# Filling the pipeline of a local attention: two load queues, copies ahead of the bias, a later weight fold, idle products of ones

### What is the reference?

```python
x = x + _L0_conv_ref(_gn(x), w_qkv, pos_emb, w_out, b_out)      # local attention
t = _to_tokens(x)
t = t + _L1_attn_ref(_ln_t(t), W, b)                            # linear attention
t = t + _L1_ffn_ref(_ln_t(t), W, V, gamma, beta)                # recurrence
x = _from_tokens(t, x)

def _gn(v, G=32, eps=1e-5):
    g = v.reshape(B_, H_, W_, G, C_ // G)
    m = jnp.mean(g, axis=(1, 2, 4), keepdims=True)
    s = jnp.var(g, axis=(1, 2, 4), keepdims=True)
    return ((g - m) / jnp.sqrt(s + eps)).reshape(v.shape)

def _L0_conv_ref(x, w_qkv, pos_emb, w_out, b_out):              # WS 7, 4 heads of 32
    x = jnp.roll(x, (-DISP, -DISP), axis=(1, 2))
    q, k, v = to_windows(jnp.split(x @ w_qkv, 3, axis=-1))
    dots = jnp.einsum('bhwid,bhwjd->bhwij', q, k) * scale
    attn = jax.nn.softmax(dots + bias + MASK, axis=-1)
    out = jnp.einsum('bhwij,bhwjd->bhwid', attn, v)
    return jnp.roll(merge(out) @ w_out + b_out, (DISP, DISP), axis=(1, 2))

def _L1_attn_ref(x, W, b):
    q, k, v = split(x @ W.T + b)
    q, k = jax.nn.elu(q) + 1.0, jax.nn.elu(k) + 1.0
    num = jnp.einsum('bti,btij->btj', q, jnp.cumsum(jnp.einsum('bti,btj->btij', k, v), axis=1))
    den = jnp.einsum('bti,bti->bt', q, jnp.cumsum(k, axis=1))[..., None] + 1e-06
    return num / den
```

### What does the change do?

The eight first unit loads are issued alternately by SyncE and ScalarE, with `group` waited for by itself; the loads for the linear attention's weights are issued right behind the local attention's late constants. PE multiplies `ones` by `ones` 32 times into a bank that is free, before its first step. A one-element exponential is issued on ACT before its first copy. DVE measures units 8, 9 and 10 after the group variance, and for units 0 to 3 copies the values out ahead of the bias. The preparation of the linear attention's weights is cut in two: PE's column sums and DVE's copy of them out of PSUM at steps 2 and 3, and the rest on DVE at step 20.

```diff
@@ -34,7 +34,6 @@
 HALF = SEGP // 2
 TURN_UNITS = TURN // 2
 AGREE = 5e-7
-PREPARE = (1, 3)
 
 
 def at_least(eng, sem, value):
@@ -43,11 +42,11 @@
         eng.wait_ge(sem, value)
 
 
-def pipeline(step, first, last, unroll, following, join):
+def pipeline(step, first, last, unroll, following, join, prepare):
 
     for n in range(first, last):
         step(n, n % unroll)
-        if n in PREPARE or n >= join:
+        if n in prepare or n >= join:
             next(following)
     for _ in following:
         pass
@@ -140,6 +139,7 @@
         qT = sb("qT", [128, S, ROWTOK])
         kb = sb("kb", [128, S, 2, ROWTOK])
         own = sb("own", [128, 2])
+        spare = sb("spare", [1, 1])
         prob = sb("prob", [128, S, 2, PAIRS, 2, WPAD])
         peak = sb("peak", [128, S, PAIRS * HEADS])
         total = sb("total", [128, S, PAIRS * HEADS])
@@ -156,6 +156,7 @@
 
         first_consts, late_consts, dve_blank, pool_blank = (sem("wa_first_consts"), sem("wa_late_consts"), sem("wa_dve_blank"),
                                                             sem("wa_pool_blank"))
+        group_in, ones_set = sem("wa_group_in"), sem("wa_ones_set")
         bias_set, exponent_set = sem("wa_bias_set"), sem("wa_exponent_set")
         x_loaded = [sem(f"wa_x_loaded{i}") for i in range(XS)]
         t_loaded = [sem(f"wa_t_loaded{i}") for i in range(S)]
@@ -203,6 +204,7 @@
 
         run = dict(first=-AHEAD, last=NU + 6, unroll=XS)
         JOIN = NU - 3
+        FILL = 4
 
         if True:
             @block.sync
@@ -229,7 +231,7 @@
                         dst = x1[n // NWR, token:token + tiles * (q - p), :].rearrange("(a p) c -> p a c", p=q - p)
                         sp.dma_start(dst, y[p:q, k, t:t + tiles, :]).then_inc(stored[k], 16)
 
-                for n in range(NWR):
+                for n in range(0, NWR, 2):
                     load_channels(n, n)
                 sp.dma_start(shift_mask[:, :, :].rearrange("p a b -> p (a b)"), shift_mask_d).then_inc(late_consts, 16)
                 sp.dma_start(position[:, :], position_d).then_inc(late_consts, 16)
@@ -246,17 +248,21 @@
                     for k in range(S):
                         sp.wait_ge(stored[k], stores_before(NWR * (image + 1), k))
 
-                pipeline(step, **run, following=linear["sync"](sp, await_image), join=JOIN - 3)
+                pipeline(step, **run, following=linear["sync"](sp, await_image), join=JOIN - 3, prepare=(1 - AHEAD, 2 - AHEAD))
 
             @block.tensor
             def _(pe):
+                pe.wait_ge(ones_set, 1)
+                for _ in range(32):
+                    nc.tensor.matmul(b_y[:, 0:C], ones[:, :], ones[:, :], start=True, stop=True)
+
                 def group_moments(n, k):
 
                     if k % NWR != NWR - 2 or not inside(n + 2, NU):
                         return
                     m = (n + 2) // NWR
                     if m == 0:
-                        pe.wait_ge(first_consts, 64)
+                        pe.wait_ge(group_in, 16)
                     pe.wait_ge(spread_out, (m + 1) * 2)
                     if inside(n, NU):
                         pe.wait_ge(q_out, n + 1)
@@ -272,7 +278,7 @@
                 def keys(n, k):
                     if inside(n, NU):
                         if n == 0:
-                            pe.wait_ge(first_consts, 64)
+                            pe.wait_ge(first_consts, 48)
                             pe.wait_ge(pool_blank, 1)
                         pe.wait_ge(normed, n + 1)
                         at_least(pe, k_out, n)
@@ -343,6 +349,7 @@
                         return
                     if n == 0:
                         pe.wait_ge(late_consts, 64)
+                        pe.wait_ge(linear["summed_out"], 1)
                     pe.wait_ge(o_out, n + 1)
                     at_least(pe, summed, n)
                     tiles = tiles_in(k)
@@ -364,12 +371,12 @@
                     keys(n + 1, k + 1)
                 released = dict(u=(q_out, NU), qk=(k_out, NU), v=(v_out, NU), at=(biased, NU), kv=(p_out, 2 * NU),
                                 num=(o_out, NU), gram=(summed, NU))
-                pipeline(step, **run, following=linear["tensor"](pe, released), join=JOIN)
+                pipeline(step, **run, following=linear["tensor"](pe, released), join=JOIN, prepare=(2, 24))
 
             @block.vector
             def _(dve):
                 nc.vector.memset(b_s[:, :, :], 0.0).then_inc(dve_blank, 1)
-                nc.vector.memset(ones[:, :], 1.0)
+                nc.vector.memset(ones[:, :], 1.0).then_inc(ones_set, 1)
 
                 def set_bias(n):
 
@@ -473,21 +480,32 @@
                     add_up(n - 2, k - 2)
                     invert(n - 2, k - 2)
                     residual(n - 4, k - 4)
-                    measure(n + STATS, k + STATS)
+                    if not NWR <= n + STATS < STATS:
+                        measure(n + STATS, k + STATS)
                     group_variance(n, k)
+                    if n == -1:
+                        for later in range(NWR, STATS):
+                            measure(later, later)
                     set_bias(n)
+                    if n < FILL:
+                        values_out(n, k)
                     add_bias(n, k)
                     find_peak(n, k)
-                    values_out(n, k)
-                pipeline(step, **run, following=linear["vector"](dve), join=JOIN)
+                    if n >= FILL:
+                        values_out(n, k)
+                pipeline(step, **run, following=linear["vector"](dve), join=JOIN, prepare=(3, 20))
 
             @block.scalar
             def _(act):
-                nc.scalar.dma_start(group[:, :], group_d).then_inc(first_consts, 16)
+                for n in range(1, NWR, 2):
+                    nc.scalar.dma_start(xT[:, n], x_cm[:, n, :]).then_inc(x_loaded[n], 16)
+                nc.scalar.dma_start(group[:, :], group_d).then_inc(group_in, 16)
                 nc.scalar.dma_start(wqkv[:, :], w_qkv).then_inc(first_consts, 16)
                 nc.scalar.dma_start(own[:, :], own_d).then_inc(first_consts, 16)
                 nc.scalar.dma_start(ident[:, :], ident_d).then_inc(first_consts, 16)
-                act.wait_ge(first_consts, 64)
+                act.wait_ge(exponent_set, 1)
+                nc.scalar.activation(spare[:, :], exponent[0:1, 0:1], ACT.Exp)
+                act.wait_ge(first_consts, 48)
 
                 def keys_out(n, k):
                     if not inside(n, NU):
@@ -547,7 +565,7 @@
                     values_out(n, k)
                     probabilities_out(n - 3, k - 3, 1)
                     exps(n - 1, k - 1)
-                pipeline(step, **run, following=linear["scalar"](act), join=JOIN)
+                pipeline(step, **run, following=linear["scalar"](act), join=JOIN, prepare=(23, 24))
 
             @block.gpsimd
             def _(pool):
@@ -612,7 +630,7 @@
                     normalise(n + 1, k + 1)
                     weigh(n - 2, k - 2)
                     keep_tokens(n - 1, k - 1)
-                pipeline(step, **run, following=linear["gpsimd"](pool), join=JOIN)
+                pipeline(step, **run, following=linear["gpsimd"](pool), join=JOIN, prepare=(23, 24))
 
 
 def linear_attention(nc, ctx, x1, t2, attn_wt, attn_b, masks_d, ident, ones, exponent, ln2_rstd, gram, bank,
@@ -660,7 +678,7 @@
         u2 = sb("u2", [P, S, 2, E])
         b_u, b_qk, b_v, b_at, b_kt, b_kv, b_num, b_gram = bank
 
-        consts, prep, summed = sem("la_consts"), sem("la_prep"), sem("la_summed")
+        consts, prep, summed, summed_out = sem("la_consts"), sem("la_prep"), sem("la_summed"), sem("la_summed_out")
         folded = sem("la_folded")
         loaded = [sem(f"la_loaded{i}") for i in range(XS)]
         stored = [sem(f"la_stored{i}") for i in range(XS)]
@@ -750,7 +768,6 @@
 
             def tensor(pe, released):
                 pe.wait_ge(consts, 48)
-                pe.wait_ge(prep, 1)
                 nc.tensor.matmul(b_gram[:, 0:3 * C], ones[:, :], raw[:, :], start=True, stop=True).then_inc(summed, 1)
                 yield
                 pe.wait_ge(folded, 1)
@@ -984,6 +1001,9 @@
                     yield
 
             def vector(dve):
+                dve.wait_ge(summed, 1)
+                nc.vector.tensor_copy(fold[:, :], b_gram[:, 0:3 * C]).then_inc(summed_out, 1)
+                yield
                 nc.vector.memset(mv[:, :, :, :, :], 1.0)
                 nc.vector.memset(minus_one[:, :], -1.0)
                 nc.vector.memset(plus_one[:, :], 1.0)
@@ -999,10 +1019,9 @@
                     dve.wait_ge(prep, links[0])
 
                 link(nc.vector.tensor_scalar(bias[:, 0:2 * C], bias[:, 0:2 * C], 1.0, None, ALU.add))
-                dve.wait_ge(summed, 1)
-                link(nc.vector.tensor_tensor(fold[:, :], bias[:, :], b_gram[:, 0:3 * C], ALU.subtract))
+                dve.wait_ge(summed_out, 1)
```

(4 more changed lines are left out.)

### What did one profiled run look like?

One profiled execution on the slowest core, in us unless ns is written; L12 is line 12 of the kernel. 1 busy time (PEld: TensorE's weight loads), 2 busy tenths in 40 slices (PEclk: granted clock), 3 DMA queues, 4 the chain that ended last, 5 costly groups with the idle time before them and its releaser, 6 DMA issues.

```text
span 1863.6 us, 57678 instructions
## 1 busy us (share of the span) xinstructions
PE 1819.5 (98%) x19572; PEld 1611.6 (86%) x19572; DVE 1524.8 (82%) x4707; ACT 1216.4 (65%) x3183; POOL 1014.2 (54%) x1177
## 2 busy tenths in 40 slices
PE   5999999999999999899999999999999998999998
PEld 4888888888888888799999999999999997788886
DVE  6888888888888888688888888888888886566665
ACT  4888888888888888566666666666666665333333
POOL 5888888888888888533333333333333434432331
PEclk9999999999999999999999999999999999999999
DMA  4333333333333332122222222222223222556543
GB/s 147 106 106 106 106 106 106 106 106 106 106 106 106 106 85 80 47 72 68 69 69 66 70 69 64 69 69 67 69 69 92 69 64 83 205 175 221 186 165 126
DMA packets 207875, 186.99 MB, mean 100 GB/s; under 512 B 14696, under 2 KB 191712, under 8 KB 207584
## 3 DMA queue, kind: packets, MB, share of 16 engines
q1 hardware_dynamic: 207008, 182.93, 32.7%
q10 hardware_dynamic: 576, 0.33, 0.1%
HBM read 105.93 MB, written 77.27 MB: 98 GB/s over the span
## 4 chain that ended last, share of the span: by engine, by line
PE 96%; DVE 1%; DMA 1%; ACT 0%; issue 0%; POOL 0%; SPq 0%; DVEq 0%; POOLq 0%; ACTq 0%
PE k_psum L781 9%; PE k_psum L336 7%; PE k_psum L286 6%; PE k_psum L279 6%; PE k_psum L304 6%; PE k_psum L351 5%; PE k_psum L320 5%; PE k_psum L1402 5%; PE k_psum L1393 5%; PE k_psum L832 5%; PE k_psum L846 5%; PE k_psum L793 5%; PE k_psum L850 5%; PE k_psum L816 5%; PE k_psum L861 5%; PE k_psum L270 4%
## 5 line engine op out<-in xcount | busy, mean ns | idle before, releaser
L965 POOL TENSOR_SCALAR la_spread<-la_mv 128x4 f32<-128x4 f32 x203 | 46.2, 228 | 481.6 <-DVE la_mv L1069 481.6
L587 POOL TENSOR_TENSOR wa_prob<-wa_prob,wa_peak 128x784 f32<-128x784 f32 x128 | 195.0, 1523 | 119.4 <-DVE wa_peak L469 119.4
L911 ACT ACTIVATE la_ve<-k_psum 128x256 f32<-128x256 f32 x196 | 75.6, 386 | 231.8 <-PE k_psum L793 231.8
L971 POOL TENSOR_TENSOR la_rstd<-la_spread,k_exponent 128x4 f32<-128x4 f32 x203 | 209.9, 1034 | 17.3 <-POOL la_spread L965 0.7
L1461 ACT ACTIVATE sc_y<-k_psum,sc_cols 128x256 f32<-128x256 f32 x208 | 98.6, 474 | 180.8 <-PE k_psum L1402 180.8
L781 PE MATMUL k_psum<-la_uT,la_wt 128*128 128x256 f32 x784 | 201.9, 380 | 0.0
L594 POOL TENSOR_TENSOR wa_prob<-wa_prob,wa_inv 128x784 f32<-128x784 f32 x128 | 195.1, 1525 | 11.3 <-DVE wa_inv L430 11.3
L1025 DVE SCALAR_TENSOR_TENSOR la_fqk<-k_psum,la_raised 128x512 f32<-128x512 f32 x196 | 135.6, 692 | 77.3 <-ACT la_raised L903 77.2
L1189 POOL TENSOR_TENSOR sc_ub<-sc_tb,sc_scan_rstd 128x3584 f32<-128x3584 f32 (+6 forms) x22 | 93.2, 4239 | 175.7 <-PE k_psum L1383 174.0
L461 DVE TENSOR_TENSOR wa_prob<-k_psum,wa_bias 128x784 f32<-128x784 f32 x128 | 124.9, 976 | 74.7 <-PE k_psum L304 74.7
L903 ACT ACTIVATE la_raised<-k_psum,la_minus_one 128x512 f32<-128x512 f32 x196 | 134.8, 688 | 42.9 <-PE k_psum L781 42.7
(11 more groups left out here) (137 smaller groups left out, 5294.5 us busy)
## 6 DMA issues: line engine op xcount, KB each, us to landing
wa_xT<-in_x_cm SPq DMA_DIRECT2D x128, 196.0 KB, 3.3
la_xc<-x SPq DMA_DIRECT2D x196, 128.0 KB, 2.1
t<-la_tn SPq DMA_DIRECT2D x196, 128.0 KB, 2.1
sc_tb<-t SPq DMA_DIRECT2D x12, 1792.0 KB, 8.2
out<-sc_ob SPq DMA_DIRECT2D x12, 1792.0 KB, 13.1
wa_xw<-in_x_tok SPq DMA_DIRECT2D x64, 224.0 KB, 2.7
wa_xw<-in_x_tok SPq DMA_DIRECT2D x64, 168.0 KB, 2.3
x<-wa_y SPq DMA_DIRECT2D x64, 168.0 KB, 2.8
```

Source lines behind the costliest of these rows:

```text
L587: nc.gpsimd.tensor_tensor(s, s, peak[:, k % S, :].unsqueeze(2).broadcast_to([128, PAIRS * HEADS, WIN]), ALU.subtract).then_inc(lowered, 1)
L971: nc.gpsimd.tensor_tensor(rstd[:, n % S, :], spread[:, :], exponent[:, 0:4], ALU.pow).then_inc(rooted, 1)
```

### How long did it take before?

| | before |
|---|---|
| time, median of 3 | 1868.79 us (1865.89 to 1869.9) |
| the profiled execution's own time | 1865.68 us |
| its span in the profile | 1863.6 us |
| PE busy | 1819.5 us (98%) |
| DVE busy | 1524.8 us (82%) |
| ACT busy | 1216.4 us (65%) |
| POOL busy | 1014.2 us (54%) |
| PE busy in 0:10, 10:20, 20:30, 30:40, 40:50 us | 0.00, 5.29, 6.09, 8.78, 10.00 us |
| chain that ended last, share of the span | PE 96%, DVE 1%, DMA 1% |

### What happened to the run time?

New time over old: 0.9985, so close to no change.

| | before | after |
|---|---|---|
| time, median | 1866.99 us (1865.41 to 1869.9, 20 runs) | 1864.54 us (1861.01 to 1867.15, 20 runs) |
| ratio after / before, 95% interval | | 0.9985 (0.9979 to 0.9991) |
| the profiled execution's own time | 1865.68 us | 1866.37 us |
| its span, mean granted clock | 1863.6 us, 0.996 | 1864.7 us, 0.992 |
| PE busy | 1819.5 us | 1831.3 us |

The change makes the kernel 0.15% faster, 2.45 us. Executions of one kernel differ by 3 to 8 us over the kernels measured here, and this goes with TensorE's granted clock: the changed kernel took 1861.01 us at a mean clock of 0.995 and 1866.37 us at 0.992. The profiled execution of before lies near the low end of its times and that of after near the high end of its own, so the two spans stand in the other order than the medians.

A forecast was written before the change was run, and what follows sets the result against it. PE was taken to bound the kernel from about 37 us on, the change acting on the fill before. 1868.8 us less 7.4 us in the fill plus 1.2 us at unit 20 gave 1862.6 us, range 1859.0 to 1866.8 us.

The forecast's parts named there:

- 7.4 us won in the fill: Fill before about 37 us: values of unit 4 start at about 34.6 us, not 41.98 us, moving all the rest forward.
- 1.2 us lost at unit 20: Unit 20: DVE has about 2.1 us of preparation against 0.58 us of slack per unit, stalling PE 1.2 us.
- First keys near 15.2 us as before: Start: statistics come some 1.5 us sooner, but 32 products of ones ending at 11.9 us precede the group product.
- 2.6 us by the first scores, as PE would be warm and the table loaded: Unit 0, keys to first scores: warm keys without the 1.28 us table load behind them gain 2.6 us.
- About 3 us because units 1 to 3 no longer wait for the values' copy behind bias and peak: Fill, units 1 to 3: that wait, 1.59 us of idle at 24.34 us, goes; gain about 3 us.
- 2.4 us as the weight preparation leaves the fill, less 0.6 us: Fill, 29.18 to 31.61 us: the preparation leaves the chain, 2.4 us, while 0.6 us stays as the copy.
- POOL as the pace of units 1 to 3: Fill, counter-case: POOL, not the values' copy, paces these units; with cold products and 2 us lost at unit 20, about 1870 us.

### Why was the prediction right in its direction and too high in the gain?

The forecast was 1862.6 us: 7.4 us won in the fill, 1.2 us lost at unit 20. Measured were 1864.54 us against 1866.99 us before, 2.45 us or 0.15% faster (0.9979 to 0.9991). The time lies inside the stated range of 1859.0 to 1866.8 us, but the gain is well under half of the 6.2 us forecast, and a change within 0.2% had been given a chance of 0.18 only. Part of that is luck: the forecast started from 1868.8 us, the median of three executions, and 20 executions gave 1866.99 us. In the profiled execution the fill won 3.05 us for 7.4 us.

**The main cause.** The gain that lasts comes from the start: loads on two queues and statistics of the first image that no longer stand behind those of later units. With the products of ones, the copies' order and the preparation's place undone together (the start alone), the kernel's full pipeline (the bias of unit 4) began 2.99 us sooner than before and the ratio was 0.9987 (0.9977 to 0.9996). Its first keys started 2.54 us sooner: 1.85 us because the group product's input was ready sooner (9.51 for 11.36 us), 0.69 us behind that product, where the variance no longer waits for two later units' statistics and POOL's first two normalisations took 1.33 us for 1.81 us, with DVE idle beside them. The queues and the later statistics were not tried one by one. The products of ones, the values' copies ahead of the bias and the preparation at unit 20 win and lose about as much among them. With the products alone left out, the lead was 4.88 us at unit 4 and 3.04 us at unit 24, where the start alone led by 2.99 and 2.98 us: what the copies and the emptied fill win, step 20 takes back. Without the products the ratio was 0.9984, with the preparation put back into the fill 0.9984, with the copies back behind the bias 0.9993; all intervals overlap that of the whole change (0.9985).

**First keys near 15.2 us as before.** Right: 15.12 us. The products of ones lasted 10.17 us (forecast 9.8 us; 14 cold and 18 warm ones at the stated prices make 10.0 us) and held the group product from 9.80 to 12.17 us. That it came out even has a part that was not foreseen: the group product started 0.81 us later than before (12.17 for 11.36 us), and the pause behind it shrank from 3.35 to 2.67 us. With the products left out, the first keys started at 12.85 us.

**2.6 us by the first scores, as PE would be warm and the table loaded.** This missed in the profiled execution. PE idled 2.67 us between the group product and the first keys, the clock was granted at 0.73 on average in 12 to 18 us, that is 1.2 GHz for much of it (PE is cold), and keys and queries took 1.65 and 1.51 us as before. From the first keys to the first scores it took 3.89 us (before 4.59 us) where I had taken 2.6 us off; in executions where the clock held, 2.56 us, which is 2.03 us off. Taking the table load of 1.28 us away won nothing by itself: as long as PE is cold the load is hidden behind PE's own work (without the load and without the products of ones, 4.54 us for 4.59 us). With PE warm it would stand in the way: keys of 0.90 us, the load and ACT's copies of 1.07 and 0.50 us make some 3.7 us to the first scores instead of 2.56 us, an estimate from these rows that was not tried. The products warm the clock, but the pause behind them can cool it again, and which of the two happens differs from one execution to the next: of five executions with this pause of 2.67 us the first keys were cold in two and warm in three. The Trainium skill's "TensorE: Matmul & The Clock Gate", section "What's actually happening", says that the window over which activity is watched is free-running and does not reset when a kernel starts, so that the number of cold matmuls varies from run to run. The traces agree: the same 32 products took 8.76, 9.38, 9.51, 10.17 and 10.30 us in five executions.

**About 3 us because units 1 to 3 no longer wait for the values' copy behind bias and peak.** This is the step that failed. The wait of 1.59 us ahead of unit 1's values did go, but 1.98 us ahead of unit 2's keys took its place: POOL subtracts unit 0's peak before it normalises unit 2, and the copy ahead even puts that peak later: the bias of unit 0 started 4.60 us behind warm first keys with the copy ahead and 3.60 us with it behind. The kernel before already shows how little room there was, in its timeline:

```profile
24.98 0.68 POOL L580 TENSOR_SCALAR wa_xn<-wa_xT,wa_rstd,wa_shift 128x392 f32<-128x392 f32 x1
...
26.22 0.93 PE L279 MATMUL k_psum<-wa_xn,wa_wqkv 128*128 128x392 f32 x2
```

POOL had unit 2 ready at 25.66 us, only 0.56 us before PE came to its keys. With the copies moved ahead, the clock fell in the pause before these keys (0.51 granted in 25 to 28 us), and keys and queries of unit 2 cost 1.67 + 1.51 us. From the first keys to the bias of unit 4 the copies' order was worth 0.58 us (24.83 us with the copies ahead, 25.41 us with them behind, first keys warm in both), by the ratios some 1.5 us with intervals that overlap, and by neither 3 us. With POOL's normalisation put first in the fill the wait was gone, the clock held, the stretch from first keys to the bias of unit 4 shrank from 24.83 to 22.25 us, and the fill's lead became 7.43 us (ratio 0.998). That this equals the forecast 7.4 us is chance, as it took a further edit. I had named POOL as the pace of units 1 to 3 only among the ways in which the time could come out higher, and should have carried it in the sum.

**2.4 us as the weight preparation leaves the fill, less 0.6 us.** Too high, 1.8 us forecast: put back there the preparation lengthened the stretch from the first keys to unit 4 by 1.11 us. DVE had idle time in the fill that took up the rest, 2.21 us before the values' copy of unit 2 in the changed kernel.

**1.2 us lost at unit 20.** The mechanism was right and the size too small: 1.82 us. Two things were missing. Behind step 20 stands the group statistic of the next image; with the preparation at step 22 instead, the loss was 1.28 us. And at step 20 POOL is at work beside DVE: two of the preparation's instructions took 1.65 us there and 0.85 us when they were put back into the fill, where POOL was idle. The Trainium skill's "GPSIMD Engine Reference", section "Specifications", says that GpSimd shares its SBUF interfaces with VectorE and contends with instructions in a two-port mode or with two SBUF inputs. The traces agree for the two-input one: 0.92 us beside POOL's work, 0.56 us without. Whether the other, 0.73 against 0.29 us, runs in such a mode no row shows.

**What differs from execution to execution.** Between executions of one kernel 3 to 8 us come and go with the granted clock (for the changed kernel, 1861.01 us at 0.995 and 1866.37 us at 0.992), more than the measured gain. It acts in the fill (two executions of the same fill led by 3.05 and 4.98 us at unit 4) and at the two hand-overs of stages, where PE idles. The trace of the changed kernel lost 0.80 and 0.60 us more there than that of the one before, with 0.77 and 0.74 of the clock granted around the two hand-overs for 0.89 and 0.83. Of the six variants of the changed kernel, five show the lower pair in their traces and the one with POOL's normalisation first the higher, so a lower clock there does not belong to every such kernel. Whether the change makes it more frequent stays open.

### What carries over to other kernels?

Before moving an operation out of a wait, follow each in-order engine of the pipeline through the same steps: here the next wait stood on another engine, one unit further on, and cost 1.98 us and the clock. The time at which that engine had its result ready in the old kernel, 0.56 us before it was needed, is read from the trace before the change. Warming products have to be set against what waits behind them: here they delayed the one small product that all else needed by 2.4 us, and in two of five executions the clock fell again in the pause that followed. A block of work moved from the fill to the full pipeline need not be cheaper there: two of its instructions took twice as long beside a busy POOL, and the block cost 1.82 us, where in the fill it cost 1.11 us.

### What did the runs show of the hardware?

- The clock fell with pauses of PE of 1.97 to 2.00 us: in three executions with the changed fill, and in the one without products, the keys of unit 2 were cold behind them. Pauses of 1.57 and 1.48 us in the execution with the copies behind the bias left it at 1.00. The length of the pause alone does not decide: behind 2.32 us of idling in the kernel before (the weights' column sums at 29.47 us) and behind 2.67 us in three of five executions with products of ones, PE was still warm.
- The cold stretch at the start of a program does not show as a lower granted clock. Without the products of ones the first keys took 1.64 us and were cold, while the view by windows showed 1.00 as granted:

```profile
12.00:18.00 6.00, 5.15 (x45) 1.00 1.06 294
```

- Two issuing queues brought the eight loads' statistics from 11.21 to 9.80 us, though the DMA engines' share in the first 10 us rose only from 0.76 to 0.79: the issue of the eight loads ended at 2.57 us instead of 4.48 us. The Trainium skill's "DMA: Bandwidth & Descriptors", section "Issuing engines are not separate DMA queues", says that transfers from any issuing engine run on the same 16 DMA engines and interleave. The trace agrees: 248 GB/s moved before and 257 GB/s after in those 10 us.
